# GIN pass of a graph network: where the edge bias enters the PSUM banks

## The chip, the cores and the metric

The kernel runs on one core of a Trainium2 chip. The metric is the device time of one execution in microseconds (us), from start to end on that core. Before the change it is 4086.55 us, the median of three runs (4085.72 to 4086.66).

## The reference

The program is a graph network on 50000 nodes and 50000 edges, sorted by destination, with 256 features per node and 128 attributes per edge. A GIN layer with batch norm is followed by a residual and a layer norm, then three GCN layers, a second residual and a second layer norm. Only the GIN layer is touched by the change:

```python
e = edge_attr @ W_edge + b_edge          # 50000 x 128 times 128 x 256, plus the bias of 256
msg = relu(x[src] + e)
agg = segment_sum(msg, dst, num_segments=x.shape[0])
h = (1.0 + eps) * x + agg
h = relu(h @ W1 + b1) @ W2 + b2
```

The bias `b_edge` is one row of 256 values that is added to the product of every edge.

## The kernel before

The kernel is a row of passes: constants, a search for the edge windows, the GIN pass, the batch norm's scale, a norm pass, two GCN passes and a last pass. Each pass streams over 196 pairs; a pair is two tiles of 128 nodes. The edges that point into two neighbouring pairs (a quad) lie in a window of 5 blocks of 128 edges; the even pair handles 3 of them (`pair.new` = 3), the odd pair 2.

In the GIN pass (`gin_pass`, from L672) the work of a pair is cut into stages with a lag each. All engines run the same helper `pipeline`: a step number k runs from 0 on, and in step k a stage with lag n works on pair k-n. An engine's instructions are in the order in which its `step` function lists them, and they run strictly in that order; between engines only semaphores set the order. What each engine does in step k, in its order:

- TensorE: waits for `msg_split`, `select_done` and `h0_done`, then sums messages into nodes (lag 6, `agg_ps`, 10 or 12 matmuls); the edge products (lag 3, `edge_ps`, L772 to L783); the first dense layer (lag 10, `h1t_ps`, 12 matmuls); the second dense layer (lag 12, `h2t_ps`, 12 matmuls); four transposes of h (lag 8); two or three transposes of edge attributes (lag 1, `attr_ps`).
- ScalarE: the first layer's Relu out of PSUM, four activations of 256 columns (lag 11, L819 to L829); the second layer's output, two of 256 (lag 13); the rounding of the transposed h (lag 9, L845); the rounding of the transposed attributes (lag 2, L851); the rounding of the messages, Relu of 768 or 512 columns (lag 5, L858).
- VectorE: h (lag 7, L906); messages out of `edge_ps` plus gathered rows (lag 4, `raw`, L915, signals `rows_added`); selection matrices (lag 5); the low parts of h1, h0 and the attributes (lags 11, 9, 2); batch statistics (lag 14); the low part of the messages (lag 5, L957). Once in 8 steps it first makes a table of indices (`table`, seven small instructions from L873).
- GpSimd gathers rows of x by indirect DMA, five for a quad (L371). SyncE issues the loads and the stores.

Values are held as a high and a low part in a 32-bit matmul format, so each product takes three matmuls. An edge block's product is one group in a PSUM bank of `edge_ps`, which has four slots of 256 columns and is not double-buffered. The group opens with a matmul of `two_ones` with `b_edge2` (L779): two rows hold the high and low part of the bias, and ones in two rows carry their sum to all 128 partitions. Three matmuls of the attributes with the weights follow (L781). TensorE waits ahead of the group for `attr_split` (VectorE's low part, a step earlier) and for `rows_added` of the pair before (VectorE has read the banks):

```python
if pair := at(3):
    b = pair.slot % 2
    pe.wait_ge(attr_split, pair.done())
    if pair.has(1):
        pe.wait_ge(rows_added, pair.before(1))
```

ScalarE's first stage in a step waits for three things. `h2_done` of `before(2)` is the one for the buffer of `h1t_hi`, which the second dense layer of pair k-13 reads; TensorE issues that layer in step k-1:

```python
act.wait_ge(h1_done, pair.done())
if pair.has(2):
    act.wait_ge(h2_done, pair.before(2))
    act.wait_ge(h1_split, pair.before(2))
```

The semaphore `rows_in` counts four DMAs of the constants pass (64); `dst_in` counts two DMAs of the search pass.

Of the kernel before, what the change touches and what calls it, by code (L numbers as in the profile page):

```python
# [20 lines left out]
P = 128  # L21
D = 256
# [218 lines left out]
def search(nc, keep, dram):  # L241

    c = keep
    COLS = NT
    TILES = 4
    with ExitStack() as stack:
        m = Memory(nc, stack)
# [19 lines left out]
        found = m.ps("found", [P, TILES + 1, 512])  # L267
        broken_sum = m.ps("broken_sum", [P, 1])
        start_row = m.ps("start_row", [P, P])
        dst_in = m.sem("dst_in")  # L270
        pool_done = m.sem("search_pool_done")
        chain = m.sem("search_chain")
        looked = m.sem("search_looked")
# [1 line left out]
        with nc.Block() as block:  # L275

            @block.sync
            def _(sp):
                sp.dma_start(dst_i[:, 0:COLS], dram["dst"][0:P * COLS].rearrange("(p c) -> p c", p=P))\
                    .then_inc(dst_in, 16)  # L280
                sp.dma_start(dst_i[:, COLS:COLS + 2],
                             dram["dst"][COLS:COLS + P * COLS].rearrange("(p c) -> p c", p=P)[:, 0:2])\
                    .then_inc(dst_in, 16)

            @block.gpsimd
            def _(pool):
# [9 lines left out]
            @block.vector  # L296
            def _(dve):
                nc.vector.memset(rows[:, COLS + 2:COLS + 3], 1.0)
                nc.vector.memset(broken[:], 0.0).then_inc(chain, 1)
                dve.wait_ge(pool_done, 4)  # L300
                nc.vector.tensor_copy(limit[:], limit_i[:])
                nc.vector.tensor_copy(own_limit[:], own_limit_i[:])
                nc.vector.tensor_copy(bound[:], bound_i[:])
                nc.vector.tensor_copy(rows[:, COLS + 1:COLS + 2], row_start_i[:]).then_inc(chain, 1)
                dve.wait_ge(dst_in, 32)
                nc.vector.tensor_copy(rows[:, 0:COLS + 1], dst_i[:, 0:COLS + 1]).then_inc(chain, 1)
                dve.wait_ge(chain, 3)
                nc.vector.tensor_scalar(upto[:], limit[:], rows[:, COLS:COLS + 1], None, ALU.is_le).then_inc(chain, 1)
                dve.wait_ge(chain, 4)
                nc.vector.scalar_tensor_tensor(out=chosen[:], in0=limit[:], scalar=rows[:, 0:1], in1=upto[:],  # L310
                                               op0=ALU.is_gt, op1=ALU.mult).then_inc(chain, 1)
                nc.vector.tensor_tensor(falls[:], rows[:, 0:COLS], rows[:, 1:COLS + 1], ALU.is_gt).then_inc(chain, 1)
                dve.wait_ge(chain, 6)
                nc.vector.tensor_reduce(broken[:, 6:7], falls[:], AX.X, ALU.add).then_inc(chain, 1)
                dve.wait_ge(looked, TILES + 1)
                nc.vector.tensor_tensor(less[0:NQ], found[0:NQ, :, 0:COLS],
                                        own_limit[0:NQ].rearrange("p (t o) -> p t o", o=1)
                                        .broadcast_to([NQ, TILES + 1, COLS]), ALU.is_lt).then_inc(chain, 1)
                dve.wait_ge(chain, 8)
                nc.vector.tensor_reduce(count[0:NQ], less[0:NQ], AX.X, ALU.add).then_inc(chain, 1)  # L320
                dve.wait_ge(chain, 9)
                nc.vector.tensor_tensor(partly[0:NQ], count[0:NQ], found[0:NQ, :, COLS + 2], ALU.mult)\
                    .then_inc(chain, 1)
                dve.wait_ge(chain, 10)
                nc.vector.tensor_tensor(before[0:NQ], partly[0:NQ], found[0:NQ, :, COLS + 1], ALU.add)\
                    .then_inc(chain, 1)
                dve.wait_ge(chain, 11)
                nc.vector.tensor_scalar(rel[0:NQ], before[0:NQ, 1:TILES + 1], before[0:NQ, 0:1], None, ALU.subtract)\
                    .then_inc(chain, 1)
                dve.wait_ge(chain, 12)  # L330
                nc.vector.tensor_tensor(broken[0:NQ, 0:4], rel[0:NQ], bound[0:NQ, 0:TILES], ALU.is_gt)
                nc.vector.tensor_tensor(broken[0:NQ, 4:6], rel[0:NQ, 1:3], bound[0:NQ, TILES + 1:TILES + 3],
                                        ALU.is_lt).then_inc(chain, 1)
                dve.wait_ge(chain, 13)
                nc.vector.tensor_reduce(nbroken[:], broken[:], AX.X, ALU.add).then_inc(chain, 1)
                dve.wait_ge(looked, TILES + 2)
                nc.vector.tensor_scalar(c["starts"][0:1, 0:NQ], start_row[0:1, 0:NQ], 0.0, float(E), ALU.max, ALU.min)
                dve.wait_ge(looked, TILES + 3)
                nc.vector.tensor_scalar(c["fast"][:], broken_sum[:], 0.0, None, ALU.is_equal).then_inc(chain, 1)
                dve.wait_ge(chain, 15)  # L340
                nc.vector.tensor_copy(c["fast_i"][:], c["fast"][:])
                nc.vector.tensor_scalar(c["eps1"][:, 0:1], c["eps"][:], 1.0, None, ALU.add)

                nc.vector.tensor_scalar(c["self_w"][:], c["eps"][:], c["fast"][:, 0:1], 1.0, ALU.mult, ALU.add)
# [327 lines left out]
def gin_pass(nc, keep, dram):  # L672


    c = keep
    with ExitStack() as stack:
        m = Memory(nc, stack)
# [16 lines left out]
        edge_ps = m.ps("edge_ps", [P, 4, D])  # L694
# [13 lines left out]
        gathered = [m.sem(f"gin_gathered{s}") for s in range(RING)]  # L708
        stored = [m.sem(f"gin_stored{s}") for s in range(RING)]
        names = ("attr_turned attr_rounded attr_split edge_done select_done rows_added msg_rounded "  # L710
                 "msg_split agg_done h0_done h0_turned h0_rounded h0_split h1_done h1_ready h1_split h2_done h2_ready stats_done")
        (attr_turned, attr_rounded, attr_split, edge_done, select_done, rows_added, msg_rounded,
         msg_split, agg_done, h0_done, h0_turned, h0_rounded, h0_split, h1_done, h1_ready, h1_split, h2_done, h2_ready,
         stats_done) = (m.sem("gin_" + n) for n in names.split())

        LANDED = 16 * GROUP_QUADS
# [1 line left out]
        def load_windows(eng, number, landed):  # L718

            for k in range(GROUP_QUADS):  # L720
                q = number * GROUP_QUADS + k
                start = eng.value_load(c["starts"][0:1, bass.ds(q, 1)], min_val=0, max_val=E)
                eng.dma_start(c["window"][:, bass.ds(q, 1)].rearrange("p o b t -> p (o b) t"),
                              dram["edges"][bass.ds(start, SLOTS), :].rearrange("(b p) t -> p b t", p=P))\
                   .then_inc(landed, 16)

        with nc.Block() as block:
# [33 lines left out]

            @block.tensor
            def _(pe):
                def step(at):
                    if pair := at(6):
                        b, half = pair.slot % 2, pair.quad_slot % 2
# [5 lines left out]
                    if pair := at(3):  # L772
                        b = pair.slot % 2
                        pe.wait_ge(attr_split, pair.done())
                        if pair.has(1):
                            pe.wait_ge(rows_added, pair.before(1))
                        terms = products([attr_hi[:, b], attr_lo[:, b]], [c["w_edge_hi"], c["w_edge_lo"]])
                        for k in range(pair.new):
                            nc.tensor.matmul(edge_ps[:, k], c["two_ones"][:], c["b_edge2"][:], start=True, stop=False)  # L779
                            for n, (a, w) in enumerate(terms):  # L780
                                last = nc.tensor.matmul(edge_ps[:, k], a[:, k * P:(k + 1) * P], w[:],  # L781
                                                        start=False, stop=n == len(terms) - 1)
                        last.then_inc(edge_done, 1)  # L783
                    if pair := at(10):
                        b = pair.slot % 2
# [28 lines left out]
            @block.scalar  # L814
            def _(act):
                load_windows(act, 1, windows_next)

                def step(at):
                    if pair := at(11):  # L819
# [26 lines left out]
                    if pair := at(2):  # L846
                        b = pair.slot % 2
                        act.wait_ge(attr_turned, pair.done())
                        if pair.has(2):
                            act.wait_ge(edge_done, pair.before(2))  # L850
                        nc.scalar.copy(attr_hi[:, b, 0:pair.new * P], attr_ps[:, 0:pair.new * P]).then_inc(attr_rounded, 1)  # L851
                    if pair := at(5):
                        b = pair.slot % 2
                        act.wait_ge(rows_added, pair.done())
                        half, blocks = pair.quad_slot % 2, slice(*pair.blocks)
                        if pair.has(pair.block_life):
                            act.wait_ge(agg_done, pair.before(pair.block_life))
                        nc.scalar.activation(msg_hi[:, half, blocks], raw[:, b, 0:pair.new], ACT.Relu).then_inc(msg_rounded, 1)  # L858
# [759 lines left out]
```

## Time and profile before

| what | value |
|---|---|
| median of 3 runs | 4086.55 us |
| the profiled execution's own time | 4091.86 us |
| its span in the trace | 4089.9 us |
| TensorE matmul busy | 3658.7 us (89%) |
| VectorE busy | 3615.6 us (88%) |
| ScalarE busy | 2656.5 us (65%) |
| GpSimd busy | 2479.3 us (61%) |
| edge-bias matmuls (L779) | 490, median 279 ns each |
| first and last of them start at | 57.7 and 1221.7 us |

The GIN pass fills the trace up to about 1270 us. A matmul's duration of 0.28 us is not its cost: matmuls are pipelined, and the next one starts about 0.12 us after it. What a group of matmuls costs is therefore read from starts, not from durations. In a timeline, rows of one engine are in order of start; a bracket gives the idle time of the engine ahead of the row and what ended it, and "issue" there means that the profile names no releaser. The granted clock is a share of full speed: 1.00 is 2.4 GHz, 0.50 is 1.2 GHz.

### The profile page before, as it was taken

The numbers are of one execution on the slowest core, as the hardware profiler recorded it, in microseconds if no ns is written. First come the engines' busy times: TensorE is split into PE (matmuls) and PEld (weight loads), VectorE is DVE, ScalarE is ACT, GpSimd is POOL, SyncE is SP. The second block draws the span as 40 slices with busy tenths as digits, with TensorE's granted clock in tenths as the row PEclk, the third lists the DMA queues.
The fourth block names the chain that finished last, engine by engine and source line by source line (L and its number), as shares of the span: only waits on it lengthen the run. The fifth ranks groups of instructions, "written<-read, shape, count | busy, mean of one in ns | idle before, by whom it ended". The sixth has DMA issues, their size and how long they took to land. (4 is left out here: it accounts for less than half of the span.)

```text
span 4089.9 us, 107651 instructions
## 1 busy us (share of the span) xinstructions
PE 3658.7 (89%) x28042; PEld 3451.5 (84%) x28042; DVE 3615.6 (88%) x10190; ACT 2656.5 (65%) x6300; POOL 2479.3 (61%) x2466
## 2 busy tenths in 40 slices
PE   4999999999996888886888988788888888999999
PEld 4999999999995777776888888778888787888887
DVE  6999999999996999996888888688888887999999
ACT  1666666666664888885787877678778774444444
POOL 4444444444423555554777777577777875777776
PEclk8999999999997999998999999999999999999999
DMA  5555555555544999996776767567666676999998
GB/s 127 162 152 161 156 159 156 159 156 155 157 124 137 352 348 352 352 350 223 211 216 215 216 209 213 176 190 216 205 213 212 198 213 218 311 311 309 310 309 284
DMA packets 872506, 909.33 MB, mean 222 GB/s; under 512 B 155610, under 2 KB 772148, under 8 KB 872372
## 3 DMA queue, kind: packets, MB, share of 16 engines
q1 hardware_dynamic: 775232, 702.38, 53.6%
q0 software_dynamic: 94080, 205.13, 18.2%
q8 instruction: 53, 0.87, 0.1%
q10 hardware_dynamic: 3060, 0.29, 0.1%
q14 instruction: 81, 0.66, 0.1%
HBM read 651.10 MB, written 308.28 MB: 235 GB/s over the span
## 5 line engine op out<-in xcount | busy, mean ns | idle before, releaser
L371 POOL DMA_INDIRECT rows<-ga_scratch,node_i x980 | 1082.6, 1105 | 372.1 <-issue 280.5
L371 POOL DMA_INDIRECT rows<-x_in,node_i x490 | 510.2, 1041 | 654.3 <-DVE raw L915 505.6
L371 POOL DMA_INDIRECT rows<-gb_scratch,node_i x490 | 582.4, 1189 | 181.8 <-issue 136.6
L399 PE MATMUL gcn_agg_ps<-gcn_rows_hi,gcn_select 128*128 128x256 f32 x2156 | 574.0, 301 | 34.4 <-DVE gcn_rows_lo L1343 34.4
L399 PE MATMUL gcn_agg_ps<-gcn_rows_lo,gcn_select 128*128 128x256 f32 x2156 | 541.1, 286 | 0.0
L1463 PE MATMUL fin_agg_ps<-rows,fin_select 128*128 128x256 f32 x2156 | 530.7, 380 | 0.0
L1074 POOL TENSOR_SCALAR hot_node<-iota,node_in_tile 128x128 bf16<-128x128 f16 x490 | 300.0, 630 | 365.8 <-PE deg_ps L1129 265.5
L1362 ACT CAST gcn_rows_hi<-rows 128x768 fp32r<-128x768 f32 (+1 forms) x392 | 286.2, 731 | 348.8 <-DMA rows<-gb_scratch,node_i 173.7
L827 ACT ACTIVATE h1t_hi<-h1t_ps,b_sb 128x256 fp32r<-128x256 f32 x392 | 164.8, 472 | 454.4 <-issue 342.0
L1463 PEld LDWEIGHTS fin_agg_ps<-rows,fin_select 128*128 128x128 f32 x2156 | 410.8, 191 | 56.2
L399 PEld LDWEIGHTS gcn_agg_ps<-gcn_rows_hi,gcn_select 128*128 128x128 f32 x2156 | 417.1, 193 | 35.3 <-DVE gcn_rows_lo L1343 35.3
L1331 DVE TENSOR_TENSOR gcn_total<-gcn_agg_ps,gcn_own 128x512 f32<-128x512 f32 x392 | 269.6, 688 | 196.1 <-ACT gcn_scaled L1390 196.1
L426 PE MATMUL gcn_g_ps<-g_hi,gcn_ht_hi 128*128 128x256 f32 x1568 | 441.3, 281 | 0.7 <-ACT gcn_g L1381 0.7
L426 PE MATMUL gcn_g_ps<-g_hi,gcn_ht_lo 128*128 128x256 f32 x1568 | 438.1, 279 | 0.0
L426 PE MATMUL gcn_g_ps<-g_lo,gcn_ht_hi 128*128 128x256 f32 x1568 | 438.0, 279 | 0.0
L399 PEld LDWEIGHTS gcn_agg_ps<-gcn_rows_lo,gcn_select 128*128 128x128 f32 x2156 | 419.6, 195 | 0.0
L408 PE MATMUL gcn_ht_ps<-ident,gcn_scaled 128*128 128x128 f32 x1568 | 248.3, 281 | 182.2 <-ACT gcn_scaled L1390 182.2
L388 DVE TENSOR_SCALAR gcn_select<-iota,place 128x256 fp32r<-128x256 f32 (+1 forms) x1372 | 385.3, 346 | 25.0 <-PEq L517 13.9
L1526 ACT ACTIVATE fin_y<-fin_res,fin_shift,fin_rs 128x256 f32<-128x256 f32 x392 | 213.9, 592 | 263.9 <-DVE fin_shift L1499 263.9
L1390 ACT ACTIVATE gcn_scaled<-gcn_total,dinv 128x256 f32<-128x256 f32 x784 | 364.4, 532 | 0.0
L408 PEld LDWEIGHTS gcn_ht_ps<-ident,gcn_scaled 128*128 128x128 f32 x1568 | 174.6, 142 | 220.3 <-ACT gcn_scaled L1390 173.0
L1343 DVE TENSOR_TENSOR gcn_rows_lo<-rows,gcn_rows_hi 128x768 fp32r<-128x768 f32 (+1 forms) x392 | 321.3, 820 | 20.3 <-ACT gcn_rows_hi L1362 20.3
(175 smaller groups left out, 12369.9 us busy)
## 6 DMA issues: line engine op xcount, KB each, us to landing
own<-x_in SPq DMA_DIRECT2D x196, 256.0 KB
h_scratch<-h2t SPq DMA_DIRECT2D x196, 256.0 KB, 2.3
h2t_in<-h_scratch SPq DMA_DIRECT2D x196, 256.0 KB, 3.8
x_sb<-x_in SPq DMA_DIRECT2D x196, 256.0 KB, 4.5
x_scratch<-x SPq DMA_DIRECT2D x196, 256.0 KB, 4.4
ga_scratch<-g_out SPq DMA_DIRECT2D x196, 256.0 KB, 4.6
gcn_own<-ga_scratch SPq DMA_DIRECT2D x196, 256.0 KB
gb_scratch<-gcn_g SPq DMA_DIRECT2D x196, 256.0 KB
```

Source lines behind the costliest of these rows:

```text
L371: pool.indirect_dma_start(out=c["rows"][:, slot, b], out_offset=None, in_=source[:, :], in_offset=bass.IndirectOffsetOnAxis(ap=c["node"][: ...
L388: last = nc.vector.tensor_scalar(select[:, b, first:end], c["iota32"][:, pair.odd * PAIR + first:pair.odd * PAIR + end], c["place"][:, bas ...
L399: last = nc.tensor.matmul(out[:, j], select[:, b, j * P:(j + 1) * P], rows[:, pair.odd + b], start=n == 0, stop=n == len(terms) - 1)
L408: last = nc.tensor.transpose(out[:, h, j * P:(j + 1) * P], rows[:, j, h * P:(h + 1) * P], c["ident"][:])
L426: last = nc.tensor.matmul(out[:, j], a[:, h, j * P:(j + 1) * P], w[:, h], start=n == 0, stop=n == len(terms) - 1)
L1074: last = nc.gpsimd.tensor_scalar(hot_node[:, quad % 2, b], c["iota16"][:, 0:P], node_in_tile[:, quad, b:b + 1], None, ALU.is_equal)
L1331: nc.vector.tensor_tensor(total[:, b], agg_ps[:, b], own[:, s], ALU.add).then_inc(total_done, 1)
L1343: nc.vector.tensor_tensor(rows_lo[:, half, blocks], c["rows"][:, pair.quad_slot, blocks], rows_hi[:, half, blocks].bitcast(F32), ALU.subtr ...
L1362: nc.scalar.copy(rows_hi[:, half, blocks], c["rows"][:, pair.quad_slot, blocks])\
L1390: last = nc.scalar.activation(scaled[:, b, j], total[:, b, j], ACT.Identity, scale=c["dinv"][:, bass.ds(pair.q * 2 + j, 1)])
L1463: last = nc.tensor.matmul(agg_ps[:, b, j], select[:, s, k, j * P:(j + 1) * P], c["rows"][:, pair.quad_slot, pair.odd + k], start=False, st ...
L1526: last = nc.scalar.activation(y[:, s, j], res[:, s, j], ACT.Identity, bias=shift[:, b, j:j + 1], scale=rs[:, b, j:j + 1])
```

## The change

The matmul of L779 is gone. In its place ScalarE copies `b_edge`, which lies in all partitions of a tile in SBUF since the constants pass, into the two or three slots of `edge_ps` with one instruction, broadcast over the slots. The copy is a new stage with lag 3 in ScalarE's step, after the rounding of the attributes (lag 2) and ahead of the rounding of the messages (lag 5). The wait for `rows_added` moves from TensorE to this copy, and TensorE waits for the new semaphore `biased` instead. All three matmuls of a block now have `start=False`, so they add to what is in the bank. Two matmuls at the head of TensorE's pass (512 columns each) write all of `edge_ps` once with `start=True`; ScalarE waits for them ahead of its first step. To keep the number of semaphores, `dst_in` is dropped and its two DMAs count on `rows_in` (96 with the four constants, 112 with the opening matmuls).

```diff
-        dst_in = m.sem("dst_in")
...
-                    .then_inc(dst_in, 16)
+                    .then_inc(c["rows_in"], 16)
...
-                dve.wait_ge(dst_in, 32)
+                dve.wait_ge(c["rows_in"], 16 * 6)
...
             @block.tensor
             def _(pe):
+                for k in range(0, 4, 2):
+                    last = nc.tensor.matmul(edge_ps[:, k:k + 2].rearrange("p k d -> p (k d)"), c["ones"][:],
+                                            c["iota32"][:], start=True, stop=True)
+                last.then_inc(c["rows_in"], 16)
+
                 def step(at):
...
                     if pair := at(3):
                         b = pair.slot % 2
                         pe.wait_ge(attr_split, pair.done())
-                        if pair.has(1):
-                            pe.wait_ge(rows_added, pair.before(1))
+                        pe.wait_ge(biased, pair.done())
                         terms = products([attr_hi[:, b], attr_lo[:, b]], [c["w_edge_hi"], c["w_edge_lo"]])
                         for k in range(pair.new):
-                            nc.tensor.matmul(edge_ps[:, k], c["two_ones"][:], c["b_edge2"][:], start=True, stop=False)
                             for n, (a, w) in enumerate(terms):
                                 last = nc.tensor.matmul(edge_ps[:, k], a[:, k * P:(k + 1) * P], w[:],
-                                                        start=False, stop=n == len(terms) - 1)
+                                                        start=False, stop=n == len(terms) - 1,
+                                                        skip_group_check=True)
                         last.then_inc(edge_done, 1)
...
                 load_windows(act, 1, windows_next)
+                act.wait_ge(c["rows_in"], 16 * 7)
...
                         nc.scalar.copy(attr_hi[:, b, 0:pair.new * P], attr_ps[:, 0:pair.new * P]).then_inc(attr_rounded, 1)
+                    if pair := at(3):
+                        if pair.has(1):
+                            act.wait_ge(rows_added, pair.before(1))
+                        nc.scalar.copy(edge_ps[:, 0:pair.new], c["b_edge"][:].rearrange("p (o d) -> p o d", o=1)
+                                       .broadcast_to([P, pair.new, D])).then_inc(biased, 1)
                     if pair := at(5):
                         b = pair.slot % 2
                         act.wait_ge(rows_added, pair.done())
```

## Rows read from the trace of the kernel before

**Rows 1.** The page, part 1: busy us (share of the span) xinstructions of each engine.

```profile
PE 3658.7 (89%) x28042; PEld 3451.5 (84%) x28042; DVE 3615.6 (88%) x10190; ACT 2656.5 (65%) x6300; POOL 2479.3 (61%) x2466
```

**Rows 2.** Busy time by stretch: length, busy us (instructions) per engine, PE clock, DMA share, GB/s.

```profile
50.00:60.00 10.00, 3.52 (x16) 3.15 (x17) 0.98 (x2) 0.85 (x2) 7.83 (x8) 0.50 0.87 230
...
120.00:1200.00 1080.00, 1064.33 (x9157) 1057.78 (x9156) 978.61 (x2192) 666.54 (x1602) 455.86 (x440) 1.00 0.55 157
...
1240.00:1260.00 20.00, 13.61 (x109) 12.61 (x107) 7.63 (x16) 11.04 (x29) 0.00 (x0) 1.00 0.14 54
```

**Rows 3.** Waits, stretch 120 to 1200: waiter, released by, total us, times, longest us.

```profile
PE agg_ps L399 <- DVE h L906: 15.6, 21, 0.8
...
DVE h0t_lo L935 <- ACT h0t_hi L845: 78.0, 157, 0.5
...
ACT h1t_hi L827 <- issue: 307.3, 138, 2.8
ACT h1t_hi L827 <- PE h2t_ps L436: 108.2, 40, 3.0
```

**Rows 4.** Timeline of TensorE: start us, duration us, instruction; ranks within two steps.

```profile
613.06 0.28 PE L436 MATMUL h2t_ps<-h1t_hi,w_lo 128*128 128x256 f32 x1
...
615.14 0.28 PE L779 MATMUL edge_ps<-b_edge,two_ones 128*128 128x256 f32 x1
...
618.70 0.28 PE L436 MATMUL h2t_ps<-h1t_hi,w_lo 128*128 128x256 f32 x1
...
619.45 0.36 PE L399 MATMUL agg_ps<-msg_hi,gin_select 128*128 128x256 f32 x1
...
620.96 0.28 PE L779 MATMUL edge_ps<-b_edge,two_ones 128*128 128x256 f32 x1
...
622.36 0.28 PE L436 MATMUL h1t_ps<-h0t_hi,w_hi 128*128 128x256 f32 x1
...
624.99 0.28 PE L436 MATMUL h2t_ps<-h1t_hi,w_lo 128*128 128x256 f32 x1
```

**Rows 5.** Timeline of ScalarE, the same two steps and the start of the next.

```profile
613.43 0.84 ACT L827 ACTIVATE h1t_hi<-h1t_ps,b_sb 128x256 fp32r<-128x256 f32 x2 [2.48 <-issue]
...
616.42 0.70 ACT L858 ACTIVATE msg_hi<-raw 128x512 fp32r<-128x512 f32 x1
...
619.07 0.84 ACT L827 ACTIVATE h1t_hi<-h1t_ps,b_sb 128x256 fp32r<-128x256 f32 x2 [1.95 <-issue]
...
621.23 0.62 ACT L845 CAST h0t_hi<-h0t_ps 128x512 fp32r<-128x512 f32 x1
...
621.96 0.91 ACT L858 ACTIVATE msg_hi<-raw 128x768 fp32r<-128x768 f32 x1
...
625.35 0.84 ACT L827 ACTIVATE h1t_hi<-h1t_ps,b_sb 128x256 fp32r<-128x256 f32 x2 [2.48 <-issue]
```

**Rows 6.** Groups by form, 120 to 1200: count, busy us, mean ns, idle before.

```profile
L779 PE MATMUL edge_ps<-b_edge,two_ones 128*128 128x256 f32 x445 | 124.2, 279 | 0.0
...
L827 ACT ACTIVATE h1t<-h1t_ps,b_sb 128x256 f32<-128x256 f32 x356 | 149.6, 481 | 0.0
...
L858 ACT ACTIVATE msg_hi<-raw 128x768 fp32r<-128x768 f32 x89 | 81.2, 912 | 0.0
...
L858 ACT ACTIVATE msg_hi<-raw 128x512 fp32r<-128x512 f32 x89 | 61.9, 696 | 0.0
```

**Rows 7.** From ScalarE to TensorE: a ScalarE row and the TensorE row that waited.

```profile
1240.86 0.84 ACT L827 ACTIVATE h1t<-h1t_ps,b_sb 128x256 f32<-128x256 f32 x2
...
1241.84 0.35 PE L436 MATMUL h1t_ps<-h0t_hi,w_hi 128*128 128x256 f32 x1 [1.36 <-ACT h1t L827]
```

**Rows 8.** Timeline of VectorE: a table block, then two rows of the step above.

```profile
599.52 0.17 DVE L873 TENSOR_TENSOR raw_place<-window,quad_base 128x20 f32 x1
...
601.17 0.75 DVE L906 SCALAR_TENSOR_TENSOR h<-own,self_w,agg_ps 128x512 f32<-128x512 f32 x1 [0.17 <-issue]
...
619.22 0.68 DVE L915 TENSOR_TENSOR raw<-edge_ps,rows 128x512 f32<-128x512 f32 x1
...
624.34 0.74 DVE L906 SCALAR_TENSOR_TENSOR h<-own,self_w,agg_ps 128x512 f32<-128x512 f32 x1
```

More of the change, by code:

```diff
@@ L279, in _ @@
                 sp.dma_start(dst_i[:, 0:COLS], dram["dst"][0:P * COLS].rearrange("(p c) -> p c", p=P))\
-                    .then_inc(dst_in, 16)
+                    .then_inc(c["rows_in"], 16)
                 sp.dma_start(dst_i[:, COLS:COLS + 2],
                              dram["dst"][COLS:COLS + P * COLS].rearrange("(p c) -> p c", p=P)[:, 0:2])\
-                    .then_inc(dst_in, 16)
+                    .then_inc(c["rows_in"], 16)
             @block.gpsimd
@@ L710, in gin_pass @@
         names = ("attr_turned attr_rounded attr_split edge_done select_done rows_added msg_rounded "
-                 "msg_split agg_done h0_done h0_turned h0_rounded h0_split h1_done h1_ready h1_split h2_done h2_ready stats_done")
+                 "msg_split biased agg_done h0_done h0_turned h0_rounded h0_split h1_done h1_ready h1_split h2_done h2_ready stats_done")
         (attr_turned, attr_rounded, attr_split, edge_done, select_done, rows_added, msg_rounded,
-         msg_split, agg_done, h0_done, h0_turned, h0_rounded, h0_split, h1_done, h1_ready, h1_split, h2_done, h2_ready,
+         msg_split, biased, agg_done, h0_done, h0_turned, h0_rounded, h0_split, h1_done, h1_ready, h1_split, h2_done, h2_ready,
          stats_done) = (m.sem("gin_" + n) for n in names.split())
```

## The prediction, made before the changed kernel was run

> **What bounds the kernel now.** I read the page's busy table first: TensorE 89%, VectorE 88%, too close to name a bound for the whole [rows 1]. So the bound has to be read by stretch. In the GIN pass, 120 to 1200 us, TensorE is busy 1064 of 1080 us at the full clock, VectorE 979, ScalarE 667 [rows 2]. That stretch has 89 message roundings of 768 columns (even pairs) and 89 of 512 (odd pairs), so it holds 178 pairs [rows 6]. That is 1080 / 178 = 6.07 us per pair. The waits say who bounds whom [rows 3]: TensorE waited 15.6 us in all, VectorE 78.0 us for ScalarE's rounding of h, ScalarE 307.3 + 108.2 us at the head of its step. TensorE bounds the pass, and every matmul taken out of it looks like profit.
>
> Then the timelines, since the change also adds a dependence. In a step TensorE issues messages, edges, layer 1, layer 2, transposes. Take the two steps of [rows 4]. Step B (odd pair's edges, 2 blocks) ends its second layer at 618.70 + 0.28 = 618.98; step A (even pair's edges, 3 blocks) ends it at 624.99 + 0.28 = 625.27; the step ahead ended at 613.06 + 0.28 = 613.34. The periods are 5.64 and 6.29, together 11.93 us without a table. The reader is to lay [rows 5] beside them: ScalarE's steps begin at 613.43, 619.07 and 625.35, each 0.08 to 0.09 us after TensorE's second layer ended. The waits' view puts most of these waits down to "issue" (138 of 178) and 40 to h2t_ps, but the times are the same, and the code has the wait: ScalarE's first stage needs `h2_done` of the second layer that TensorE issued last in the step before. ScalarE's whole step k therefore lies behind nearly all of TensorE's step k-1.
>
> **The change, part by part.**
>
> Removed: 490 matmuls, at a pace of (622.36 - 620.96) / 12 = 0.117 us each with twelve in the edge group [rows 4]: 57 us of TensorE, 0.35 us in step A, 0.23 in step B. That is all that can be won.
>
> Added on ScalarE: 196 copies of 768 or 512 columns from SBUF into PSUM. No row shows ScalarE writing PSUM. The nearest rows read SBUF and have the same sizes, the message rounding at 0.91 and 0.70 us [rows 6]. Below: the 512-column rounding of h takes 0.62 [rows 5], which is 0.08 less than 0.70, so 0.83 and 0.62 by the same step. Above: as if it were three or two operations of 256 columns. One takes 0.48 [rows 6] and two merged take 0.84 [rows 7], so each further one costs 0.36: 1.20 and 0.84. I take 0.91 and 0.70. The Trainium skill (ScalarE: Activation LUTs, What ACT_TABLE_LOAD costs) prices an activation with immediates at 186 ns plus 0.833 ns a column, an estimate of 0.83 and 0.61 us; by that the sum below would be about 16 us smaller. This trace's SBUF rows of the same sizes are longer by 0.08.
>
> Moved: the edge matmuls of step k now wait for `biased`, the fifth of the six stages in ScalarE's step k, behind four activations of layer 1, two of layer 2, the rounding of h and that of the attributes. That is the whole case.
> - Step A: ScalarE starts at 619.07, and its message rounding, whose place the copy takes, at 621.96 [rows 5]. The copy ends at 621.96 + 0.91 = 622.87. From an end on ScalarE to the start of a waiting matmul is 1240.86 + 0.84 = 1241.70 to 1241.84, so 0.14 us [rows 7]: 623.01. The edges now start at 620.96: 2.05 us later. The first matmul after a wait is 0.35 long and not 0.28 [rows 7], +0.07. Three matmuls go, -0.35. Net +1.77.
> - Step B: 616.42 + 0.70 + 0.14 = 617.26 against 615.14, +2.12; +0.07; -0.23. Net +1.96.
>
> Nothing behind it gives this back, since it closes a ring: end of layer 2, ScalarE's eight instructions and the copy, edges, layer 1, end of layer 2. TensorE's only cover after layer 2 is its transposes and the messages. The new two-step period is 11.93 + 3.73 = 15.66, 7.83 per pair against 6.07: +1.76. The short waits for the table's late h (15.6 us in all) vanish in the slack and are already in the 6.07.
>
> The wait that the copy brings along, `rows_added` of pair k-4, costs nothing here: VectorE's `raw` starts at 619.22 and ends at 619.90, 2 us ahead of the copy's place at 621.96 [rows 5, 8]. What is queued behind the copy is ScalarE's message rounding, later by the copy's 0.9; VectorE's low part of the messages, then h, wait for it. In the new period, counted from the end of layer 2, the copy ends at 3.89, the rounding at about 4.75, the low part at 5.7, h at 6.4; a table block adds 601.17 - 599.52 = 1.65 [rows 8], 8.0. TensorE wants h at the new period of step A, 6.29 + 1.77 = 8.06, plus the 619.45 - 618.98 = 0.47 of the transposes [rows 4]: 8.53. So this second path has 0.5 us to spare even with a table, which always follows a step A.
>
> At nothing: the opening matmuls and ScalarE's wait for them (TensorE is idle then: at 50 to 60 us it was busy 3.52 of 10 us, with 16 matmuls, waiting for its first loads [rows 2]); without that cover some 2 us, once. The exchange of `dst_in` for `rows_in` adds no wait, as the constants were there long before. SyncE's, ScalarE's and GpSimd's DMA issues keep their places.
>
> The sum: the ring is whole from step 14 (first pair in lag 13, next to last stage) to step 198 (last edge group), 185 steps x 1.76 = 326 us. The first 11 edge steps have few or none of the activations ahead of the copy; their loss lies between 0 and 11 x 1.76 = 19, I take 9. Together +335 us on the profiled execution's 4091.86 (span 4089.9 and 2 us around it), so 4427. The median of the runs is 5.3 below that execution; 4086.55 + 335 = 4422 us.
>
> **Rivals.**
> 1. TensorE's clock falls. With 2 us of idle time in every 7.8, TensorE might be granted 0.50 instead of 1.00, as it was in 50 to 60 us at 35% busy [rows 2]. Everything from the first edge matmul to the end of layer 2, about 4.0 us in A and 3.6 in B, would double: 185 x 3.8 = 700 us more, 5120 us. Against it: from 1240 to 1260 us, where the steps have run out of messages, TensorE is busy 13.6 of 20 us in gaps of 1.36 us [rows 2, 7] and keeps 1.00. The Trainium skill (TensorE: Matmul & The Clock Gate, Part 1) has the clock fall to half for an array that has been idle, and says that it comes back under load; this kernel's new gaps would be longer than those of the drain, so the trace bears on it but doesn't close it. Chance 5%.
> 2. Faster. ScalarE's late start is not the second layer's doing in the 138 waits called "issue" [rows 3]; its step can run ahead, and the copy is in the bank before TensorE asks. It decides from the point where the copy ends less than 2.0 us after layer 2, against 3.89 worked out above. Then the 57 us come off: VectorE's own work, 1080 less its idle 78, is 5.6 us per pair, still under TensorE's 6.07 - 0.29 = 5.78. 4030 us. Against it: all three starts at 0.08 to 0.09 us behind layer 2. Chance 3%.
> 3. A smaller loss: ScalarE is freed by layer 1, which ends 12 matmuls or 1.4 us ahead of layer 2, in most steps, and TensorE waits only for the rest: 1.76 - 1.4 = 0.36 per pair, 185 x 0.36 = 67, 4155 us. The same rows speak against it. Chance 5%; if it held with a cheaper copy the change would be worth nothing either way, 1%.
>
> **How the numbers follow.** 86% for the forecast, the rest as given. Its own width: the copy at its low end takes 0.08 x 185 = 15 off, the early steps 9, the 0.14 latency (against 0.09 on the way in) another 9, so 4389; the copy at its high end adds (0.29 + 0.14) / 2 x 185 = 40, the early steps 10, so 4472. I widen the low end to 4375, as an order of instructions that shifts a little may hide a tenth of a microsecond. The range 4375 to 4472 holds four fifths of the chance. Changes under 0.2% (8 us) can't be told from none; faster by more has 3%, within 1%, slower 96%.
>
> **What would show it.** In the changed kernel's waits, TensorE waiting for ScalarE's `edge_ps` copy about 2.0 us at a time, some 190 times, near 380 us; in 400 to 800 us TensorE busy about 75% at a granted 1.00; steps of ScalarE still starting 0.1 us behind the last h2t_ps matmul, 15.7 us for two; the copy at 0.91 and 0.70; the passes after the GIN pass unchanged in length. A copy in place before TensorE asks, a wait well under 1 us, or a clock under 1.00 in the pass would each prove a step wrong.

## The result: 12.0% slower, 4585 us, and the profile after

The changed kernel takes 4584.8 us (median of nine runs; eight lie between 4574.7 and 4599.5, one took 12502 us for a cause that isn't known, and the ratio leaves that one out). Against the kernel before, timed beside it, the ratio is 1.1203 with a 95% interval of 1.1185 to 1.1221, some 492 us. The forecast was 4422, +8.2%, with 4472 as its upper end. The direction was right and the size was not: a third of the loss was not in the sum.

The profiled execution took 4572.0 us, its span is 4570.0. First the page of the changed kernel, parts 1 and 2 (busy time, then tenths of the span in 40 slices):

```profile
PE 3810.6 (83%) x27556; PEld 3575.5 (78%) x27556; DVE 3628.7 (79%) x10190; ACT 2779.9 (61%) x6496; POOL 2491.2 (55%) x2466
...
PE   4777777777777776888878998897888888899999
...
PEclk8888898888888888999999999998999999999999
```

TensorE has 486 fewer rows than in [rows 1] (490 bias matmuls less, four for the two opening ones) and yet 152 us more busy time. The clock row tells why: in the slices of the GIN pass, the first fifteen, it reads 8 in all but one, where the rest reads 9. The stretches of the changed kernel, with the columns of [rows 2], make it exact, and two single microseconds show that the average is made of two levels, 1.00 (2.4 GHz) and 0.50 (1.2 GHz):

```profile
400.00:800.00 400.00, 310.69 (x2263) 302.52 (x2262) 258.81 (x575) 203.80 (x468) 126.93 (x117) 0.90 0.38 111
...
120.00:1600.00 1480.00, 1154.85 (x8382) 1125.16 (x8381) 953.74 (x2117) 746.83 (x1710) 467.61 (x430) 0.89 0.38 111
...
612.00:613.00 1.00, 1.00 (x11) 1.00 (x11) 0.93 (x4) 0.00 (x0) 0.00 (x0) 1.00 0.48 138
...
620.00:621.00 1.00, 1.00 (x7) 1.00 (x6) 1.00 (x3) 0.00 (x0) 0.00 (x0) 0.50 0.41 122
```

The waits of the changed kernel, 120 to 1600 us, answer [rows 3]: TensorE's 15.6 us for VectorE's h are gone, and in their place are 325 us, in 171 waits of up to 1.9 us, ahead of the edge group.

```profile
PE edge_ps L783 <- DVE attr_lo L951: 162.7, 86, 1.9
PE edge_ps L783 <- ACT edge_ps L859: 162.5, 85, 1.9
...
ACT h1t_hi L831 <- issue: 563.1, 131, 5.1
ACT h1t_hi L831 <- PE h2t_ps L435: 170.9, 40, 5.0
```

Half of them are put down to VectorE's `attr_lo`. In the code TensorE does wait for that one, but for the pair that was split a step earlier; the profile names whoever signalled last, and in every second step `attr_lo` of the next pair ends a few hundredths after the copy. All 171 are the copy's. (In a step A the copy ends at 610.65 in the rows below, and VectorE's `attr_lo`, which starts at 610.31 and takes 0.41, at 610.72.) In the timeline, TensorE's and ScalarE's rows of two steps (ends of layer 2 are at the row's start plus 0.28):

```profile
606.53 0.28 PE L435 MATMUL h2t_ps<-h1t_hi,w_lo 128*128 128x256 f32 x1
...
610.80 0.35 PE L783 MATMUL edge_ps<-w_edge_hi,attr_hi 128*128 128x256 f32 x1 [1.91 <-DVE attr_lo L951]
...
614.55 0.28 PE L435 MATMUL h2t_ps<-h1t_hi,w_lo 128*128 128x256 f32 x1
...
618.66 0.35 PE L783 MATMUL edge_ps<-w_edge_hi,attr_hi 128*128 128x256 f32 x1 [1.88 <-ACT edge_ps L859]
...
619.44 0.29 PE L435 MATMUL h1t_ps<-h0t_hi,w_hi 128*128 128x256 f32 x1
...
621.77 0.41 PE L435 MATMUL h2t_ps<-h1t_hi,w_hi 128*128 128x256 f32 x1
...
623.69 0.28 PE L435 MATMUL h2t_ps<-h1t_hi,w_lo 128*128 128x256 f32 x1
```

```profile
606.90 0.84 ACT L831 ACTIVATE h1t_hi<-h1t_ps,b_sb 128x256 fp32r<-128x256 f32 x2 [4.96 <-issue]
...
609.78 0.87 ACT L859 COPY edge_ps<-b_edge_sb 128x768 f32<-128x768 f32 x1
...
614.87 0.84 ACT L831 ACTIVATE h1t_hi<-h1t_ps,b_sb 128x256 fp32r<-128x256 f32 x2 [3.44 <-PE h2t_ps L435]
...
617.86 0.65 ACT L859 COPY edge_ps<-b_edge_sb 128x512 f32<-128x512 f32 x1
...
624.01 0.84 ACT L831 ACTIVATE h1t_hi<-h1t_ps,b_sb 128x256 fp32r<-128x256 f32 x2 [4.94 <-PE h2t_ps L435]
```

The reader sees the ring of the forecast: layer 2 ends at 606.81, ScalarE starts at 606.90, the copy ends at 610.65, the edges start at 610.80. The step A from 606.90 to 614.87 is 7.97 us long, for 8.06 forecast. The next one, a step B, runs to 624.01: 9.14 us for 7.60 forecast. Its copy and its edges are on time (617.86 + 0.65 = 618.51, edges at 618.66). The excess is in the matmuls: layer 1 takes 621.77 - 619.44 = 2.33 us for twelve, 0.19 each, where the start of layer 1 and the last matmul of layer 2 in [rows 4] give (624.99 - 622.36) / 23 = 0.114. The slow stretch begins about a microsecond after the edges have started, at 619.8, and is over at 623.1, before the step ends.

Other steps show that it doesn't belong to step B. Four starts of ScalarE's step bound a step A, a step B and a step A again:

```profile
553.68 0.84 ACT L831 ACTIVATE h1t_hi<-h1t_ps,b_sb 128x256 fp32r<-128x256 f32 x2 [3.39 <-PE h2t_ps L435]
...
563.28 0.84 ACT L831 ACTIVATE h1t_hi<-h1t_ps,b_sb 128x256 fp32r<-128x256 f32 x2 [5.07 <-issue]
...
572.43 0.84 ACT L831 ACTIVATE h1t_hi<-h1t_ps,b_sb 128x256 fp32r<-128x256 f32 x2 [4.95 <-issue]
...
580.46 0.84 ACT L831 ACTIVATE h1t_hi<-h1t_ps,b_sb 128x256 fp32r<-128x256 f32 x2 [3.49 <-issue]
```

Here a step A is slow (9.60 us), then a step B (9.15), and the next step A is not (8.03). Between 300 and 1600 us the starts bound 149 steps, 8.65 us long on the mean. 69 of them have the forecast's length, 8.06 (A) and 7.60 (B) on the mean; 80 are 9.59 (A) and 9.15 (B), 1.54 us longer. Slow and full-length steps alternate, but for two slow ones in a row every 11 to 17 steps, where the slow one changes from A to B or back.

Over the whole pass, the last batch statistics start at 1756.7 us and not at 1268.9: +487.8. What follows is 2813.3 us and was 2821.0, unchanged within what executions differ by. The first pair's output is stored at 107.0 instead of 98.2: 8.8 us for the early steps.

### The profile page after: what moved, and what is told of

Read it like the earlier page. It is cut to its first block and busy times, and to the rows that moved or that the text cites. A ratio compares the mean times of both kernels' runs of the same rounds, so it can differ in the third digit from the quotient of the medians.

```text
span 4570.0 us, 106897 instructions
## 1 busy us (share of the span) xinstructions
PE 3810.6 (83%) x27556; PEld 3575.5 (78%) x27556; DVE 3628.7 (79%) x10190; ACT 2779.9 (61%) x6496; POOL 2491.2 (55%) x2466
## 5 line engine op out<-in xcount | busy, mean ns | idle before, releaser
L370 POOL DMA_INDIRECT rows<-x_in,node_i x490 | 531.0, 1084 | 1096.9 <-DVE raw L924 948.3
L937 DVE TENSOR_TENSOR h1t_lo<-h1t,h1t_hi 128x512 fp32r<-128x512 f32 x196 | 137.2, 700 | 483.2 <-ACT h1t L831 482.3
L783 PE MATMUL edge_ps<-w_edge_hi,attr_hi 128*128 128x256 f32 x490 | 155.0, 316 | 359.8 <-ACT edge_ps L859 182.6
L783 PEld LDWEIGHTS edge_ps<-w_edge_hi,attr_hi 128*128 128x128 f32 x490 | 94.1, 192 | 393.9 <-issue 198.5
```

The lines of the kernel that those rows point to most:

```text
L370: pool.indirect_dma_start(out=c["rows"][:, slot, b], out_offset=None, in_=source[:, :], in_offset=bass.IndirectOffsetOnAxis(ap=c["node"][: ...
```

## The experiments

My theory after the result had two parts. The ring costs what was worked out, 1.76 us a pair. And the idle time that it makes lets the granted clock fall to one half in about every second step. The rival for the second part: the matmuls are slow for another cause, the copy's access to PSUM above all. A rival for the first: it is the single set of banks, or the copy itself, and not the place in ScalarE's order.

All ratios stand against the kernel before, timed on the same chip in the same series.

**Keep TensorE busy while it waits.** A spare PSUM bank, and fillers ahead of the wait:

```diff
+                        for _ in range(14):   # 7 in the second run
+                            nc.tensor.matmul(spare_ps[:, 0], c["two_ones"][:], c["b_edge2"][:], start=True, stop=True)
                         pe.wait_ge(biased, pair.done())
```

> The changed kernel with 14 filler matmuls of 256 columns into a spare PSUM bank, issued right ahead of TensorE's wait for the bias copy. They fill 14 x 0.117 = 1.6 us of the 1.9 us in which it idles. Theory: the ring (layer 2, ScalarE's step, copy, edges) costs 1.76 us a pair as forecast, and the rest of the loss, some 0.75 us a pair, is TensorE at half clock in every second step or so because it idles. Then the fillers cost nothing, the granted clock in the pass is 1.00, and the time falls to the forecast's 4420 (4400 to 4450). Rival: the matmuls between the wait and the end of layer 2 are slow for another cause (the copy's access to PSUM): then the time stays at 4575 to 4600.

> The same with 7 fillers, 0.8 us of the 1.9. Theory (the clock falls because TensorE idles long enough): idle gaps of 1.1 us are shorter than the 1.36 us of the drain at 1240 us in the kernel before, which kept 1.00, so the time is again near 4420. If only the length of idle matters little, a value between 4420 and 4575. Rival (no clock effect): 4575.

Measured: 4410.6 us, ratio 1.0777 (1.0757 to 1.0798), with 14; 4403.1 us, 1.0759 (1.0738 to 1.0780), with 7. The kernel does more work on its fullest engine and is 4% faster. Both are a little under the 4420 expected. The rows of the run with 7 fillers, first its stretch from 400 to 1000, then TensorE's waits in it:

```profile
400.00:1000.00 600.00, 524.65 (x4352) 508.67 (x4351) 432.65 (x963) 336.59 (x774) 223.37 (x194) 1.00 0.44 123
```

```profile
PE edge_ps L786 <- ACT edge_ps L862: 76.3, 78, 1.0
```

The clock is 1.00, the gap 1.0 us, and the copy is still written to the same bank at the same place. So the access to PSUM is not what slows the matmuls; idling is, and 1.0 us of it instead of 1.9 was short enough. No step of this run is slow: from 300 to 1500 us ScalarE's steps take 7.74 us on the mean, where the changed kernel's take 8.65 and those of the kernel before 6.07. The ring alone is thus 1.67 us a pair, forecast 1.76, and the difference to the changed kernel 0.91. Of that, 80 slow steps in 149 at 1.54 us are 0.83; the rest is that a step with fillers is 0.09 shorter than a full-length step of the changed kernel, which no run explains. By the ends of the pass (1268.9 before, 1584.0 with 7 fillers, 1756.7 changed) it is 315 us for the ring with the early steps and 173 between the runs with and without fillers.

**The wait without the copy.** The kernel before, bias matmul and all, with one wait more:

```diff
                         pe.wait_ge(attr_split, pair.done())
+                        if not pair.last():
+                            pe.wait_ge(attr_rounded, pair.done() + 1)
```

> The kernel before with one wait more: TensorE's edge group also waits for ScalarE's rounding of the attributes of the same step. No copy, the bias matmul stays. Theory of the ring: the wait alone makes it. Step A: 621.70 + 0.43 + 0.14 = 622.27 against 620.96, +1.31, +0.07; step B: 616.05 + 0.54 + 0.14 = 616.73 against 615.14, +1.59, +0.07; 1.52 us a pair, 185 x 1.52 = 281, about 4370 with the clock at 1.00, and more (up to 4500) where it falls. Rival: the loss comes from the copy itself or from the bank it writes: then this is within 20 us of before.

Measured: 4350.2 us, ratio 1.0637 (1.0618 to 1.0657), 261 us for 281 worked out. Its rows, 400 to 1000 us:

```profile
400.00:1000.00 600.00, 502.31 (x4120) 486.13 (x4120) 440.96 (x991) 299.56 (x723) 218.56 (x201) 1.00 0.44 127
```

```profile
PE edge_ps L781 <- ACT attr_hi L853: 97.1, 80, 1.4
```

Nothing was added but a wait for a signal that ScalarE gave anyway. That is four fifths of the ring's price: a dependence costs by where its signal stands in the other engine's order, not by the work that hangs on it. The clock kept 1.00 with gaps of up to 1.4 us.

**A smaller copy.** Place and waits of the change, 16 columns instead of 768 or 512. This kernel leaves out the fresh bias in the other columns, so its sums are wrong and only its time counts:

```diff
-                        nc.scalar.copy(edge_ps[:, 0:pair.new], c["b_edge"][:].rearrange("p (o d) -> p o d", o=1)
-                                       .broadcast_to([P, pair.new, D])).then_inc(biased, 1)
+                        nc.scalar.copy(edge_ps[:, 0, 0:16], c["b_edge"][:, 0:16]).then_inc(biased, 1)
```

> The changed kernel with the copy cut to 16 columns (the other columns get no fresh bias, so the sums are wrong there). Copy 0.22 to 0.3 us instead of 0.87 and 0.66; everything else, waits too, stays. The ring gets shorter by 0.5 us a pair and TensorE's idle gap falls from 1.9 to about 1.35 us. Theory with the clock: gaps of 1.36 us left 1.00 where only the wait was added, so this lies 0.5 x 185 = 95 under the version with fillers (4403): 4310. Without the clock's effect: 4575 - 95 = 4480.

Measured: 4322.7 us, ratio 1.0581 (1.0558 to 1.0604), 13 us over the 4310 expected. Its stretch from 400 to 1000 us and TensorE's waits in it:

```profile
400.00:1000.00 600.00, 485.93 (x4036) 471.67 (x4036) 455.54 (x1027) 316.70 (x826) 217.51 (x205) 1.00 0.45 131
```

```profile
PE edge_ps L783 <- ACT edge_ps L859: 114.1, 83, 1.5
```

The copy takes 0.24 us, TensorE's gap is at most 1.5, and the clock stays at 1.00. Half a microsecond less in the ring brings 251 us back against the version of the next experiment, timed beside it, which is as slow as the change. The pass ends at 1495.7 us, 88 us ahead of the version with 7 fillers (1584.0): that is the ring's part, 95 worked out. The other part is the clock's, with no filler in the kernel: none of its steps is slow.

**Two sets of banks, same place.** `edge_ps` with six slots (the odd pair in 4 and 5), the copy waits for `rows_added` of two pairs back:

```diff
-                        if pair.has(1):
-                            act.wait_ge(rows_added, pair.before(1))
+                        if pair.has(2):
+                            act.wait_ge(rows_added, pair.before(2))
```

> The six slots of edge_ps and the wait for rows_added of two pairs back, but the copy at the change's own place in ScalarE's step (after the attributes' rounding). Theory: the ring goes through the copy's place, not through the banks, so the second set of banks is worth nothing: 4575, as the change, clock losses included. Rival (the single set of banks, with the copy waiting for VectorE's reading, is the cause): near 4060.

Measured: 4574.0 us, ratio 1.1204 (1.1184 to 1.1223), the same as the change. The usual remedy, a second buffer, does nothing, since the copy was not late for want of a free bank. (The change itself, timed once more beside the last experiment below: 4580.2 us, 1.1185, 1.1156 to 1.1214; its expectation was this.)

> The changed kernel unaltered, beside the version above on the same chip, to have its time next to the others of this series: 4575 to 4590, ratio 1.12; granted clock about 0.9 in the pass.

**The copy at the head of ScalarE's step.** The stage's lines stand ahead of the first-layer activations, and are gone from their old place:

```diff
                 def step(at):
+                    if pair := at(3):
+                        if pair.has(1):
+                            act.wait_ge(rows_added, pair.before(1))
+                        nc.scalar.copy(edge_ps[:, 0:pair.new], c["b_edge"][:].rearrange("p (o d) -> p o d", o=1)
+                                       .broadcast_to([P, pair.new, D])).then_inc(biased, 1)
                     if pair := at(11):
```

> The changed kernel with the copy moved to the head of ScalarE's step, ahead of the first-layer activations; banks and waits as in the change. The ring through layer 2 is then open: the copy waits only for VectorE's reading of the banks (raw). But ScalarE's eight other instructions come after it, and VectorE's h and raw of the next step come after those: copy 0.8, ScalarE to the rounding of h 2.65, VectorE's five instructions from there to raw's end 3.8, about 7.3 us a pair against 6.07 before. Theory: 1.2 x 185 = 225, about 4310 with the clock at full, the half clock's share on top where it falls. If the layer-2 wait were not the cause, the place in the step would change nothing: 4575.

Measured: 4366.1 us, ratio 1.0697 (1.0677 to 1.0718). The place matters, as the theory says, but I expected 4310. In ScalarE's waits of that run, 400 to 1000 us, one line replaces the two on h1t_hi; in TensorE's the edge wait is gone and two others stand there:

```profile
ACT edge_ps L826 <- DVE raw L924: 253.8, 80, 4.8
```

```profile
PE agg_ps L398 <- DVE h L915: 64.4, 77, 2.3
PE h1t_ps L435 <- ACT h1t L836: 25.9, 72, 0.6
```

A new ring has closed, through VectorE's `raw`: ScalarE's steps take 7.54 us on the mean from 300 to 1400 us, 0.2 over my 7.3. What I had left out is VectorE's table, 1.65 us in 8 steps, 0.2 a pair; it is now on the path, as one step in eight is 9.1 us long, with a wait of TensorE of 2.2 to 2.3 us. That wait also says something of the clock. Two of these waits, each with a microsecond from the stretch behind it:

```profile
547.33 0.39 PE L398 MATMUL agg_ps<-msg_hi,gin_select 128*128 128x256 f32 x1 [2.25 <-DVE h L915]
...
668.03 0.39 PE L398 MATMUL agg_ps<-msg_hi,gin_select 128*128 128x256 f32 x1 [2.27 <-DVE h L915]
```

```profile
548.00:549.00 1.00, 0.88 (x8) 0.70 (x7) 1.00 (x5) 0.82 (x2) 0.00 (x0) 1.00 0.52 93
669.00:670.00 1.00, 1.00 (x7) 1.00 (x6) 0.76 (x4) 1.00 (x3) 0.00 (x0) 0.50 0.61 165
```

Between 400 and 800 us there are seven such waits. Behind four of them the clock went to 0.50 for about 3 us, behind the other three it stayed at 1.00. So a wait of this length can bring the lower clock even when it comes once in eight steps, and doesn't always.

**The copy a step ahead.** Six slots, and the stage is ScalarE's last one, for the pair of the next step:

```diff
                         nc.scalar.activation(msg_hi[:, half, blocks], raw[:, b, 0:pair.new], ACT.Relu).then_inc(msg_rounded, 1)
+                    if pair := at(2):
+                        if pair.has(2):
+                            act.wait_ge(rows_added, pair.before(2))
+                        nc.scalar.copy(edge_ps[:, 4 * pair.odd:4 * pair.odd + pair.new], c["b_edge"][:].rearrange("p (o d) -> p o d", o=1)
+                                       .broadcast_to([P, pair.new, D])).then_inc(biased, 1)
```

> The changed kernel with edge_ps of six slots (the even pair in slots 0 to 2, the odd one in 4 and 5, so three banks) and the copy as ScalarE's last stage of the step before (lag 2), waiting for rows_added of two pairs back. Theory of the ring: the copy is done before TensorE asks, TensorE has 57 us less work, VectorE's 5.58 us a pair stays under its 5.78: 4035 (4030 to 4060). Rival (the copy into PSUM slows what runs beside it, or VectorE is the bound): 4080 or more.

> The kernel before with the bias matmul left out and nothing in its place (the edge products then lack the bias). It is the price of the 490 matmuls alone. The run with six slots and the copy a step ahead came out 30 us under before and not 57, because TensorE then waited some 0.24 us in every second step for VectorE's h. If the copy is free there, this one is the same: 4060 (within 6 us of it). If the copy costs something, this one is faster, 4035.

Measured: 4060.5 us, ratio 0.9925 (0.9908 to 0.9942), with the copy ahead; 4052.1 us, 0.9922 (0.9908 to 0.9937), with no bias at all. The two ratios are the same: done early, the copy is free in this kernel. TensorE has no wait for it left in the trace. But both are some 31 us under before by their ratios and not 57, and the 4035 expected of the first was missed (the second lies 8 us under its 4060). The timeline of the version with the copy ahead shows where the rest is, first two rows of TensorE, then two of VectorE:

```profile
603.21 0.38 PE L812 MATMUL attr_ps<-ident,attr 128*128 128x128 f32 x2
...
603.64 0.36 PE L398 MATMUL agg_ps<-msg_hi,gin_select 128*128 128x256 f32 x1
```

```profile
602.75 0.74 DVE L915 SCALAR_TENSOR_TENSOR h<-own,self_w,agg_ps 128x512 f32<-128x512 f32 x1
...
605.83 0.69 DVE L944 TENSOR_TENSOR h0t_lo<-h0t_ps,h0t_hi 128x512 fp32r<-128x512 f32 x1 [0.42 <-ACT h0t_hi L849]
```

VectorE's h ends at 603.49, TensorE's sums start at 603.64, 0.43 us after its two attribute transposes began, where it was 0.19 before (619.26 to [rows 4]'s 619.45). That is 0.24 us idle in every second step, which the waits don't list; the version without any bias shows the same 0.43. A second ring is now the tight one: end of layer 2, ScalarE up to the rounding of h, VectorE's five instructions from there to the next h, sums of messages.

**Open the second ring.** On the version above, ScalarE's rounding of h (lag 9) is put ahead of the second layer's output (lag 13); both blocks are unchanged:

```diff
+                    if pair := at(9):
+                        b = pair.slot % 2
+                        act.wait_ge(h0_turned, pair.done())
+                        if pair.has(2):
+                            act.wait_ge(h1_done, pair.before(2))
+                        nc.scalar.copy(h0t_hi[:, b], h0t_ps[:]).then_inc(h0_rounded, 1)
                     if pair := at(13):
```

> The version with six slots and the copy a step ahead (4060), with one change of order on ScalarE: the rounding of h (lag 9) goes ahead of the second layer's output (lag 13). VectorE, which waited 0.4 to 0.5 us a step for that rounding, gets it about 0.5 to 0.7 us earlier, so h and the next step's sums of messages come earlier. Theory (in the version ahead TensorE waits for VectorE's h, and that is what ate half of the 57 us): another 0.12 to 0.24 us a pair, 20 to 30 us, so 4030 to 4040. Rival: TensorE's own pace is the bound and the missing part was never there: 4060. TensorE's second layer needs the output's bank free, 2.7 us into ScalarE's step instead of 2.2, against its own start some 3.5 us in, so that isn't late.

Measured: 4042.0 us, ratio 0.9883 (0.9863 to 0.9903), 1.2% under the kernel before and, by the ratios, 17 us under the version with the copy ahead, for 20 to 30 expected. Its stretch from 400 to 1000 us and the counts of ScalarE's groups in it:

```profile
400.00:1000.00 600.00, 590.32 (x5050) 583.39 (x5048) 570.52 (x1275) 446.96 (x1033) 274.41 (x260) 1.00 0.56 163
```

```profile
L831 ACT ACTIVATE h1t<-h1t_ps,b_sb 128x256 f32<-128x256 f32 x208 | 87.4, 480 | 0.0
...
L866 ACT COPY edge_ps<-b_edge_sb 128x768 f32<-128x768 f32 x51 | 44.0, 863 | 0.0
```

ScalarE's steps take 5.82 us on the mean from 300 to 1150 us; the prediction put 6.07 - 0.29 = 5.78 on TensorE without its bias matmuls. The pass ends at 1221.2 us, 47.7 ahead of the kernel before, where the version above ended at 1236.5. So the idea of the change was worth 48 of its 57 us, once its signal stood early enough.

## Why the prediction failed, point by point

- **What bounds the kernel**: held. TensorE's pace sets the pass before, and ScalarE's step starts 0.04 to 0.09 us behind layer 2 in the changed kernel too, whether a wait is called "issue" or h2t_ps.
- **Removed, 57 us**: held as TensorE's work; the last experiment realises 48 of it.
- **The copy, 0.91 and 0.70 us**: measured 0.87 and 0.66 (0.867 and 0.655 us in the means), near the middle between the value taken and the low end. The Trainium skill's 0.83 and 0.61 (ScalarE: Activation LUTs, What ACT_TABLE_LOAD costs) were 0.04 too low here; at the head of ScalarE's step the copies took 0.80 and 0.59, and there the page's figures are above the trace. The same page (Step-by-step: what each stage is for) has PSUM as the quicker destination for ScalarE, and this trace agrees: 0.87 against 0.91 for the same size into SBUF, though the latter is a Relu and not a copy.
- **The ring, +1.77 and +1.96 us a step**: the mechanism held, and so did the size. The 69 steps of the changed kernel that aren't slow took 8.06 (A) and 7.60 us (B), the two periods worked out. With the clock held at 1.00 by fillers a pair took 7.74 for 7.83; on the pass this is 315 us for the 335 forecast, early steps included (9 us forecast, 8.8 in the changed kernel, 5.9 with 7 fillers, whose first pair is stored at 104.1).
- **The step that failed** is the one that added the ring's two steps at the full clock. The prediction named the falling clock as its first rival and gave it 5%. It then treated it as all or nothing, 700 us or none, and left it outside the range. What the runs showed is between: the clock falls in some steps and comes back within them. A step with it takes 1.54 us more, and 80 of 149 steps have it, 0.83 us a pair on the mean. Over the 185 steps of the sum that is 153 us. The measured loss is 492 and the forecast one 335, so 157 were missing, and nothing else of size is.
- **Why it was priced wrong**: the row cited against it had TensorE 68% busy at 1.00 in the drain [rows 2], but with gaps of 1.36 us [rows 7]. The new gaps were worked out at 2.0 us, longer than those, and the text said so. A row that covers only a milder case is no ground for 5%. The Trainium skill's page that was weighed there (TensorE: Matmul & The Clock Gate, Part 1) has the clock fall for an idle array and come back under load, and the trace agrees in both: 0.50 from 619.8 us, behind a wait of 1.88 us, and 1.00 again from 623.1.
- **Faster (3%) and the smaller loss (5%)**: both fell with the start times. The point from which the first decides, a copy that ends less than 2.0 us after layer 2, was met by the copy a step ahead, and it then came out faster by 31 us and not 57. What was missing is the second ring, whose 0.5 us to spare the prediction had worked out only for the long period; with that ring opened it was 48.
- **What would show it**: 171 gaps of 1.9 us between 120 and 1600 us for some 190 of 2.0 forecast, TensorE busy 78% for about 75% (310.69 of 400 us, raised by the slow matmuls), the passes behind unchanged. The clock under 1.00 was listed as what would prove a step wrong, and it did.

Why one step falls to 0.50 and the next one does not isn't settled by these runs. With gaps of up to 1.0, 1.4 and 1.5 us in every step the stretch read 1.00, with 1.9 us in every step it read 0.89 to 0.90, and with 2.3 us in one step of eight 0.98.

## What to carry to other kernels

Before an operation is moved to an idler engine, find where its signal will stand in that engine's order and what the engine's step itself waits for; if that is the work which will wait for the signal, a ring closes, and its length is the new period whatever the busy shares say. What helped here was the stage a step earlier with a second buffer; the buffer alone gave nothing, and an earlier place in the same step gave back only part. When a forecast makes TensorE idle in a pattern that the trace doesn't hold, give the lower clock a price in some of the steps, not in all or none.

## What the runs showed that I had not expected

- Filler matmuls made a kernel faster: with 14 or 7 of them in each step the time fell from 4585 to 4411 and 4403 us, since TensorE at 1.00 needs 0.115 us for a matmul of 256 columns and at 0.50 needs 0.21 (rows at 603.25 and 603.46 us of the changed kernel's timeline).
- The cost of idling is not smooth: from a gap of 1.9 us to one of 1.5, the copy shortened by half a microsecond, the kernel gained 251 us, 1.3 us a pair, of which the shorter ring explains 88 to 95.
